# One-hot matrices by per-chunk comparisons with a scalar, seven chunks on VectorE and one on ScalarE

**Profile.** One profiled execution on the slowest core, in us unless ns is written; L12 is line 12 of the kernel. 1 busy time (PEld: TensorE's weight loads), 2 busy tenths in 40 slices (PEclk: granted clock), 3 DMA queues, 4 the chain that ended last, 5 costly groups with the idle time before them and its releaser, 6 DMA issues. The chain is left out here.

```text
span 114.2 us, 3391 instructions
## 1 busy us (share of the span) xinstructions
PE 95.8 (84%) x1452; PEld 79.4 (70%) x1452; DVE 75.0 (66%) x139; ACT 68.1 (60%) x145; POOL 63.8 (56%) x69
## 2 busy tenths in 40 slices
PE   5835999989889799999995476999999778873991
PEld 4514788868668588886674366998998777762970
DVE  1199989999999999997001951848219931898021
ACT  4088969999999997995301935372026902586200
POOL 0768777767777786777767777776770000000000
PEclk9995589999999999999999955799999999999999
DMA  1799979668485579912221322221131000000000
GB/s 45 225 369 377 380 225 390 172 253 263 143 304 169 208 255 371 339 49 55 66 52 46 78 52 52 55 60 52 50 70 29 0 6 0 0 6 0 0 0 1
DMA packets 6526, 15.03 MB, mean 132 GB/s; under 512 B 1776, under 2 KB 2288, under 8 KB 6384
## 3 DMA queue, kind: packets, MB, share of 16 engines
q1 hardware_dynamic: 4464, 10.63, 26.3%
q0 software_dynamic: 2048, 4.20, 13.1%
HBM read 14.82 MB, written 0.00 MB: 130 GB/s over the span
## 5 line engine op out<-in xcount | busy, mean ns | idle before, releaser
L278 POOL DMA_INDIRECT rows<-in_tables,idx x64 | 63.3, 989 | 19.5 <-issue 19.2
L563 DVE TENSOR_TENSOR onehot<-sel_ids,ps_gram 128x1536 fp32r<-128x1536 int32 x20 | 34.9, 1745 | 2.9 <-DMA sel_ids<-in_sel_ids 2.5
L368 PE MATMUL ps_gram<-onehot,tbl_hi 128*128 128x512 f32 x80 | 23.6, 427 | 5.4 <-DVE onehot L563 5.3
L368 PEld LDWEIGHTS ps_gram<-onehot,tbl_hi 128*128 128x128 f32 x80 | 14.5, 197 | 10.8 <-DVE onehot L563 6.0
L372 PE MATMUL ps_gram<-onehot,tbl_lo 128*128 128x512 f32 x80 | 21.2, 410 | 0.0
L308 PE MATMUL ps_gram<-feat 128*32 128x27 f32 x1024 | 14.8, 199 | 7.1 <-issue 4.4
L308 PEld LDWEIGHTS ps_gram<-feat 128*32 128x32 f32 x1024 | 12.5, 115 | 10.0 <-issue 6.0
L372 PEld LDWEIGHTS ps_gram<-onehot,tbl_lo 128*128 128x128 f32 x80 | 16.2, 202 | 3.7
L325 PE MATMUL ps_l<-pairs,w_pairs 128*128 128x128 f32 x128 | 16.3, 289 | 2.5 <-DVE pairs L226 2.5
L325 PEld LDWEIGHTS ps_l<-pairs,w_pairs 128*128 128x128 f32 x128 | 15.9, 205 | 2.9 <-DVE pairs L226 2.9
L219 DVE COPY pairs<-ps_gram 32x128 f32<-32x128 f32 (+2 forms) x36 | 9.9, 275 | 9.9 <-PE ps_gram L308 9.3
(11 more groups left out here) (30 smaller groups left out, 57.9 us busy)
## 6 DMA issues: line engine op xcount, KB each, us to landing
sel_tbl<-in_sel_tbl SPq DMA_DIRECT2D x9, 512.0 KB, 3.6
sel_ids<-in_sel_ids SPq DMA_DIRECT2D x10, 256.0 KB, 4.6
rows<-in_tables,idx POOLq DMA_INDIRECT x64, 3.2
w_pairs<-in_w_pairs SPq DMA_DIRECT2D x1, 1024.0 KB, 6.2
sel_tbl<-in_sel_tbl SPq DMA_DIRECT2D x2, 256.0 KB, 4.6
w_dense<-in_w_dense SPq DMA_DIRECT2D x1, 512.0 KB, 4.4
w<-in_w SPq DMA_DIRECT2D x1, 512.0 KB, 6.9
dense_t<-in_dense_t SPq DMA_DIRECT2D x1, 256.0 KB, 6.6
```

The source lines that it names most:

```text
L278: pool.indirect_dma_start(out=rows[c % 2][:, n, :], out_offset=None, in_=tables_d, in_offset=bass.IndirectOffsetOnAxis(ap=idx[:, col:col + ...
L368: nc.tensor.matmul(ps_sel[i], tbl_hi[i % 2][:, k, :], onehot[i % 2][:, k, :], start=(k == 0), stop=False)
L563: nc.vector.tensor_tensor(onehot[i % 2][:, k0:k1, :], sel_ids[:, i, :].unsqueeze(1).to_broadcast(shape), row_number_ps[:, k0:k1].unsqueeze ...
```

**Starting point.**

- time, median of 3 runs: 116.41 us (114.95 to 116.97)
- profiled execution: 116.02 us, span 114.2 us
- PE busy: 95.8 us, 84%
- DVE busy: 75.0 us, 66%
- ACT busy: 68.1 us, 60%
- POOL busy: 63.8 us, 56%
- one-hot comparisons on DVE (L563): 34.9 us, 20 of 1745 ns
- one-hot on ACT (L471, L475): 13.4 + 10.6 us
- PE idle before L368 for the one-hot: 5.3 us

**Reference program.**

```python
e = stack([tbl_t[ids[:, t]] for t in range(26)], axis=1)   # 512 x 26 x 128
combined = concatenate([dense[:, None, :], e], axis=1)     # 512 x 27 x 128
inter = einsum('bfd,bgd->bfg', combined, combined)[:, TRIU_I, TRIU_J]   # 351 pairs
h = concatenate([dense, inter, dense], axis=1)             # 512 x 607
h = maximum(h @ W_top1 + b_top1, 0)                        # 512
h = maximum(h @ W_top2 + b_top2, 0)                        # 256
y = h @ W_top3                                             # 1
```

**Patch.** VectorE compares one chunk at a time, the ids (int32, SBUF) with one number per partition (`row_id`, SBUF) instead of a second tensor from PSUM; it makes seven chunks instead of six, all before the wait for the high part, and then the two subtractions in a row. ScalarE makes one chunk instead of two. TensorE waits for each chunk of VectorE by itself. The copy of the row numbers in PSUM is gone.

```diff
-K_DVE = [6] * SEL
-K_STEP = [k // 2 for k in K_DVE]
+K_DVE = [7] * SEL
...
-        distance = sb("distance", [P, 2, BATCH])
+        distance = sb("distance", [P, 1, BATCH])
...
                     if k < K_DVE[i]:
-                        pe.wait_ge(onehot_dve, 2 * i + (1 if k < K_STEP[i] else 2))
+                        pe.wait_ge(onehot_dve, sum(K_DVE[:i]) + k + 1)
...
             nc.vector.tensor_copy(row_id[:], row_number).then_inc(row_id_set, 1)
-            nc.vector.tensor_copy(row_number_ps, row_number).then_inc(row_ps_set, 1)
-            dve.wait_ge(row_ps_set, 1)
+            dve.wait_ge(row_id_set, 1)
             for i in range(SEL):
                 dve.wait_ge(sel_ids_in[i], 16)
                 if i >= 2:
                     dve.wait_ge(sel_psum, i - 1)
-                for step, (k0, k1) in enumerate(((0, K_STEP[i]), (K_STEP[i], K_DVE[i]))):
-                    shape = [P, k1 - k0, BATCH]
-                    nc.vector.tensor_tensor(onehot[i % 2][:, k0:k1, :],
-                                            sel_ids[:, i, :].unsqueeze(1).to_broadcast(shape),
-                                            row_number_ps[:, k0:k1].unsqueeze(2).to_broadcast(shape),
-                                            ALU.is_equal).then_inc(onehot_dve, 1)
-                    if step == 0:
-                        dve.wait_ge(hi_done, i + 1)
+                for k in range(K_DVE[i]):
+                    nc.vector.tensor_scalar(onehot[i % 2][:, k, :], sel_ids[:, i, :], row_id[:, k:k + 1],
+                                            None, ALU.is_equal).then_inc(onehot_dve, 1)
+                dve.wait_ge(hi_done, i + 1)
+                for step in range(2):
                     own = slice(step * HALF, (step + 1) * HALF)
                     nc.vector.tensor_tensor(tbl_lo[i % 2][:, own], sel_tbl[i % 3][:, own],
                                             tbl_hi[i % 2][:, own].bitcast(F32), ALU.subtract).then_inc(lo_done, 1)
```

More of the change, by code:

```diff
@@ L155, in build @@
         sel_bank = [i % 3 for i in range(SEL)]
-        row_number_ps = ps_gram[1][:, 1, 0:KSEL]
         ps_sel = [ps_gram[bank // 2][:, bank % 2, :] for bank in sel_bank]
@@ L162, in build @@
         row_id_set = sem("row_id_set")
-        row_ps_set = sem("row_ps_set")
         sel_ids_in = [sem(f"sel_ids_in{i}") for i in range(SEL)]
```

**After the run.** The edit cost 8.4% of the run time.

The changed kernel takes 126.35 us (median of 4 executions, 124.81 to 127.16) against 116.63 us of the kernel before (4 executions): ratio 1.084, 95% interval 1.048 to 1.120. (Some executions fall in a slower state of the chip; the ratio compares the others alone, the medians take all.) It is slower by 8%. The profiled execution has a span of 124.1 us, against 114.2.

A forecast was written before the change was run, and what follows sets the result against it. Late gathers were to bound the table stage: 3.4 + 31 x 1.5 + 3.2 = 53.1 us, transposes at about 54, plus 62.7 given as 116.9 of span, 118.7 of time; predicted 118.5 us, range 111.5 to 127.

The forecast's parts named there:

- The main cause: Table stage: new comparisons hold GpSimd's port half of every period, so gathers come late; slower by over 2%, chance 0.55.
- What bounds the stage: Table stage: VectorE paces it at about 4.5 us a table; changed, TensorE's 4.1 us would, gaining 4 us.
- Seven comparisons in 2.3 us: VectorE, per table: seven 512-element comparisons run at two elements a cycle, about 2.3 us, VectorE falling to about 3.6 us.
- The gathers' slack of 3.8 us: End of table stage: the 32nd gather lands at 47.7 us, the transposes needing it start at 51.50, slack 3.8 us.
- their pitch of 1.5 us: Table stage: blocking lifts gathers' mean pitch from 1.29 to 1.5 us, so the 32nd lands at 53.1 us.
- the step to 54 for longer blocks: End of table stage: transposes at about 54 us after a landing at 53.1, later still if blocks last a whole burst.
- What follows the eighth transposes: From the table stage's last transposes to the kernel's end: 62.7 us, as in the kernel before.
- The strongest other side: Table stage: GpSimd waits at most 0.3 us between short comparisons, time 112.5 us; faster by over 2% had 0.29.

**Why the prediction was right, and what it undersized.**

**The main cause.** The short comparisons shut GpSimd out while it issues the gathers, the gathered rows come late, and TensorE, which works in order, stands before its transposes. From 10 to 52 us the mean issue of a gather rose from 1031 to 1384 ns, the 32nd started at 55.13 us instead of 44.46, and the idle time before the transposes rose from nothing to 10.4 us. The stage ended at 63.32 us instead of 56.00, which is 7.3 of the 9.9 us that the span grew. Two runs close the chain. With the row numbers moved from PSUM to SBUF as the only edit, comparisons as long as ever, gathers took 1.96 us instead of 0.94, TensorE stood 13.6 us before its transposes, and the kernel took 134.1 us against 116.3. And with the change in place but all transposes fed from resident data, so that nothing waits for a gather, it took 112.3 us, less than the 116.1 of before. A third run is weaker evidence. With the comparison with a scalar as the only edit the kernel took 120.95 us (ratio 1.041) and TensorE stood 3.0 us before the transposes, but the stage ended only 0.8 us later than before; 3.1 of the 3.9 us that its profiled execution lost came behind the stage, in part at a lower granted clock of TensorE (0.72 instead of 0.87 in the stretch right behind the stage), and their cause stays open.

The Trainium skill (SBUF — State Buffer, Who interferes with whom) says that GpSimd shares a pair of SBUF ports with VectorE, and that VectorE holds it in its two-port mode, or, against GpSimd reads, with two SBUF inputs. The run with the row numbers moved to SBUF agrees with the second. For the first, the comparisons with a scalar start 0.40 us apart for 512 elements (2.86 us for seven, less the last one's 0.48, over six), less than the 0.53 us that the rows of before give at 1.04 ns an element; so they do go faster an element than the old ones, and they block gathers. That they run in the two-port mode is inferred from this, and no run shows it apart. But the traces show two kinds of block. With the moved operand every gather of 1.86 us or more ended 0.81 to 0.83 us after a comparison of three chunks, as if held near the start of its issue. In the changed kernel six gathers ended 0.11 to 0.12 us after the last comparison of a burst, as if held near the end of it; neither the moved operand nor the kernel before has such a case.

**What bounds the stage (right).** It was said that VectorE paces the table stage and that the new comparisons would leave it to TensorE at about 4.1 us a table, a gain of some 4 us to 112.5 us if nothing else happened. With gathers out of the way the stage ran at 4.1 us a table, ended at 50.8 us instead of 56.0, and the kernel took 112.3 us (109.5 to 113.2). The gain in the stage was 5.2 us rather than 4, and the work behind it took 60.3 us instead of 58.2, so that the good agreement of 112.3 with 112.5 is in part luck. The gain was real; it was hidden by a new wait.

**Seven comparisons in 2.3 us (a little low).** They took 2.86 us, and VectorE needed 4.0 us a table instead of 3.6, still just under TensorE's 4.1. It hardly mattered for TensorE, but made each burst a quarter longer.

**The gathers' slack of 3.8 us (right), their pitch of 1.5 us (undersized).** The forecast let the 32nd gather land 3.8 us before TensorE needs it, put the time from one gather to the next at 1.5 us, and had the eighth transposes start at about 54 us. They started at 58.4. The mean pitch up to the 32nd gather was (55.13 - 3.90) / 31 = 1.65 us (before, (44.46 - 3.38) / 31 = 1.33, not quite the 1.29 of the prediction); 3.90 + 31 x 1.65 + 3.3 from issue to TensorE's start gives the 58.4. That is 4.4 of the 7.2 us by which the span was forecast too short; most of the rest lies behind the stage. The sum is loose in itself: its terms give 53.1 us, the step to 54 for longer blocks has no price, and 54 + 62.7 is 116.7, not 116.9. So the direction and the path came from the mechanism, while the time, 7.9 us above the point, lies only 0.65 us inside a range of 15.5 us. The estimate took bursts as a mild and even delay. In the trace most blocked gathers took 1.1 to 1.7 us, but two, which started in the subtractions just ahead of a burst, waited until its end and took 4.07 and 3.67 us. The first of them is the fourth gather; the eighth therefore started at 17.11 us instead of 12.77, and its rows were there for TensorE only at 22.9 us.

**What follows the eighth transposes (3 us more than said).** From there on, 62.7 us were reckoned, as in the kernel before, and 124.1 - 58.4 = 65.7 came. Of that, 0.4 us lies between the eighth and the ninth transposes, with a further wait for rows of 0.6. Another 0.8 us lies in the first stretch of pair products (63.32 to 77.86 us, against 56.00 to 69.73), at a mean granted clock of 0.76 of full speed instead of 0.87. The largest part, 1.6 us, is in the last product of the pairs with their weights, which ran at 0.68 of full speed, so partly at the lower of the two levels, instead of 1.00. In both traces TensorE had stood idle for 1.9 us just before it:

```profile
113.78 5.47 PE L321 MATMUL ps_l<-pairs,w_pairs 128*128 128x128 f32 x32 [1.87 <-DVE pairs L222]
105.52 3.84 PE L325 MATMUL ps_l<-pairs,w_pairs 128*128 128x128 f32 x32 [1.92 <-DVE pairs L226]
```

The first line is of the changed kernel, the second of the one before. The same 5.47 us stand in the run with all transposes freed from the gathers and in the run with the old comparisons in the new order, so neither the wait for rows nor the new comparison is needed for them; what brings them stays open.

**The strongest other side, that GpSimd slips in between the short comparisons (partly so).** It does at times: a gather that starts at 29.86 us inside a burst takes 1.28 us, 0.34 more than undisturbed, and ends 0.67 us before the burst does. But the time could only be kept at 112.5 us if all did so.

**A rival cause, the new order and the seventh chunk.** Putting both subtractions last, with the old comparisons, made the kernel no slower, 114.5 us (ratio 0.984). The split between VectorE and ScalarE does matter: with six chunks instead of seven on VectorE the changed kernel took 120.4 us instead of 126.4. With seven chunks ScalarE has less to do, VectorE waits less for it (4.3 us before the subtractions instead of 7.9 with six), and the stretch of a table in which gathers are held is longer. Which of the two counts more was not taken apart.

How strongly pauses matter, a run shows in which the first nine groups of transposes read resident data: VectorE was busy all of the time from 10 to 45 us, the mean gather issue rose to 1907 ns, and the time fell only to 122.6 us, since TensorE then stood 13.5 us before the tenth group. A stall in front of TensorE was what had given the gathers room.

**What to carry to other kernels.**

Before making a VectorE instruction faster by a form that reads and writes only SBUF, look at what GpSimd does meanwhile; when it issues indirect DMAs, compare the lengths of issues that start inside each kind of VectorE instruction, and count the slack between the landing of the data and its first use. An operand in PSUM that looks clumsy may be what keeps the two engines apart: here the kernel got 4% slower with the faster comparison alone, and 8% slower with a seventh chunk and the new order as well. When a blocked producer feeds an engine that works in order, freeing one wait moves it to the next; only freeing all of them shows what the faster instruction is worth.

**What was not expected of the hardware.**

- One operand, moved from PSUM to SBUF, left the VectorE instruction as it was (1745 and 1754 ns) and more than doubled most of GpSimd's gather issues in the table stage (0.94 to 1.96 us).
- The blocking was nearly one-sided: the 70 comparisons with a scalar took 468 to 546 ns, while gathers took up to 4.07 us. Two gathers that began in a pair of subtractions came free only at the end of the seven comparisons behind it; another, at 17.11 us, got through in 1.39 us, in the middle of the burst behind its pair, and one that began inside a burst in 1.28 us.
- The rows of the eighth gather, whose issue began at 17.11 us amid the table loads (331 GB/s from 16 to 24 us), reached TensorE 5.8 us later, twice the run's median of 2.9 us from issue to landing. That the loads are the reason is not shown: no run takes them away, and the slowest gather of the kernel before took 6.7 us to land.
